# A four-layer graph network: GAT maxima in 64 short rows, PNA one-hots on another engine, a GATv2 mask made by a matmul

### Which function is being tuned?

```
# GAT: 8 heads of 16 features, with self loops
e     = leaky_relu(a_s[src] + a_d[dst], 0.2)
m     = segment_max(e, dst);  p = exp(e - m[dst])
out   = segment_sum(p / segment_sum(p, dst)[dst] * xp[src], dst)
# PNA: m = concat(h[dst], h[src]) @ W_pre + b_pre; mean, std, min and max of m by dst
# GATv2: one head
e     = leaky_relu(x_l[src] + x_r[dst], 0.2) @ att
alpha = exp(e - segment_max(e, dst)[dst]);  out = segment_sum(alpha/denom * x_l[src], dst)
```

### What does the change do?

- GAT: the scores are turned into 64 rows (head x step) of 128 slots. Two scans find the maxima within a step; TensorE brings the last values of the rows to one row, where two scans of 64 elements join them over the steps; TensorE turns the states back to columns, and a third scan of 128 slots spreads the maxima. The three parts of the destination scores are summed in PSUM by 24 matmuls per group instead of eight and two additions. The factor of the carried node is spread by a matmul. The helper class SoftmaxParts goes, and its work is written into the pass.
- GATv2: the load of the steps' first destinations goes; a matmul with a row of ones puts them on 128 partitions.
- PNA: ScalarE builds the one-hots (squared distance, then ReLU of 1 minus it) in place of VectorE's comparison; the tile registers are read behind the first scan.

```diff
 gat_pass, vector engine
+                def maxima_in_steps(k, i, b):
...
+                    V.tensor_tensor_scan(out=running[:], data0=MS[:, p, :], data1=scores, initial=-BIG,
+                                         op0=ALU.add, op1=ALU.max).then_inc(running_done, 1)
+                    dve.wait_ge(running_done, k + 1)
+                    V.tensor_tensor_scan(out=own[:, ::-1], data0=ME[:, p, ::-1], data1=running[:, ::-1], initial=-BIG,
+                                         op0=ALU.add, op1=ALU.max).then_inc(own_done, 1)
+                def over_steps(k, b):
...
+                    V.tensor_tensor_scan(out=state_f[:], data0=passed[:, b % 2, 0, :],
+                                         data1=ends_f, initial=-BIG, op0=ALU.add, op1=ALU.max).then_inc(state_done, 1)
+                    V.tensor_tensor_scan(out=state_b[:, ::-1], data0=passed[:, b % 2, 1, ::-1],
+                                         data1=ends_b[:, ::-1], initial=-BIG, op0=ALU.add, op1=ALU.max).then_inc(beyond_done, 1)
...
+                def maxima(k, b):
...
+                    V.scalar_tensor_tensor(running[:], MF[:, p, :], before, running[:], ALU.add, ALU.max).then_inc(joined, 1)
+                    dve.wait_ge(joined, k + 1)
+                    V.tensor_tensor_scan(out=CM[:, ::-1], data0=ME[:, p, ::-1], data1=running[:, ::-1], initial=beyond,
+                                         op0=ALU.add, op1=ALU.max).then_inc(cm_done, 1)
...
+                def body(k, i, b):
+                    maxima_in_steps(k, i, b)
+                    if not is_first(k):
+                        weighted_rows(k - 1, (b + 3) % 4, (0, 1))
+                        tiles = tiles_of(k - 1)
+                    over_steps(k, b)
+                    if not is_first(k):
+                        weighted_rows(k - 1, (b + 3) % 4, (2, 3))
+                    maxima(k, b)
+                    if not is_first(k):
+                        rescale(k - 1, tiles)
+                        add(k - 1, tiles, range(0, 3))
                     differences(k, b)
+                    if not is_first(k):
+                        add(k - 1, tiles, range(3, 6))
+                    factors_of_nodes(k)
                     if not is_last(k):
+                        edge_scores(k + 1, i + (b + 1) // 4, (b + 1) % 4)
+                    if not is_first(k):
+                        add(k - 1, tiles, range(6, GROUP))
 gat_pass, tensor engine
                 def body(k, i, b):
...
+                    ends_of_steps(k)
+                    if not is_first(k):
+                        sums(k - 1, b + 1, range(0, 2))
+                    states_to_steps(k)
+                    if not is_first(k):
+                        sums(k - 1, b + 1, range(2, 4))
+                    turn_maxima(k)
+                    if not is_first(k):
+                        sums(k - 1, b + 1, range(4, GROUP))
+                    spread_factors(k)
                     if not is_last(k):
+                        turn_scores(k + 1, b + 1)
+                    if not (isinstance(k, int) and k >= GROUPS - 2):
+                        destinations(k + 2, b, tiles)
 gat_pass, scalar engine
                 def body(k, i, b):
...
+                        node_slots(k + 2, i + (b + 2) // 4, (b + 2) % 4)
+                    squares(k, b, range(0, GROUP // 2))
+                    factor(k)
+                    squares(k, b, range(GROUP // 2, GROUP))
+                    weights(k, b)
+                    if not is_last(k):
+                        whole_steps(k + 1, b + 1)
+                    onehots(k, b)
 gatv2_pass
-                sp.dma_start(first[:], g["row_loc"].rearrange("(s e) -> e s", e=P)[0, :].partition_broadcast(P),
-                             allow_slow_non_contiguous=True).then_inc(whole_in, 16)
...
-                dve.wait_ge(whole_in, 32)
-                V.tensor_scalar(others[:], first[:], g["iota_col"][:], None, ALU.not_equal).then_inc(start, 1)
+                dve.wait_ge(step_nodes, 1)
+                for h in range(2):
+                    ins = V.tensor_scalar(others[:, h * SPAD // 2:(h + 1) * SPAD // 2], OUT[:, h, 0:SPAD // 2], g["iota_col"][:], None,
+                                          ALU.not_equal)
+                ins.then_inc(start, 1)
+                dve.wait_ge(whole_in, 16)
...
+                for h in range(2):
+                    ins = nc.tensor.matmul(OUT[:, h, 0:SPAD // 2], g["ones"][0:1, :], g["loc"][0:1, h * SPAD // 2:(h + 1) * SPAD // 2],
+                                           start=True, stop=True)
+                ins.then_inc(step_nodes, 1)
 moments_pass (PNA)
+                def onehots(k, b):
+                    nc.scalar.copy(LOC[:, b % 2, :], g["loc"][:, bass.ds(k * GROUP, GROUP)]).then_inc(loc_in, 1)
+                    wait_alone(act, loc_in, k + 1, stood)
+                    wait_alone(act, s_done, k, stood)
+                    for s in range(GROUP):
+                        ins = nc.scalar.activation(APART[:, s, :], g["iota_row"][:], ACT.Square, bias=LOC[:, b % 2, s:s + 1], scale=-1.0)
+                    ins.then_inc(apart_done, 1)
+                    wait_alone(act, apart_done, k + 1, stood)
+                    wait_alone(act, pair_done, PAIRS * (k - 1), stood)
+                    nc.scalar.activation(S[:, b % 2], APART[:], ACT.Relu, bias=g["ones"][:, 0:1], scale=-1.0).then_inc(s_done, 1)
                 def body(k, i, b):
+                    onehots(k, b)
                     squares(k, i, b)
...
-                    if not is_first(k):
-                        tiles = tiles_of(k - 1)
...
+                        if m == 0 and not is_first(k):
+                            tiles = tiles_of(k - 1)
                     if not is_first(k):
-                        add(k - 1, tiles, (0,))
-                    wait(dve, pair_done, PAIRS * (k - 1))
-                    V.tensor_tensor(S[:, c], *onehot_rows(NODES, g["loc"], k), ALU.is_equal).then_inc(s_done, 1)
-                    if not is_first(k):
-                        add(k - 1, tiles, (1, 2, 3))
+                        add(k - 1, tiles, range(PAIRS))
```

More of the change, by code:

```diff
@@ L882, in onehot_rows @@
             loc[:, bass.ds(k * GROUP, GROUP)].unsqueeze(2).to_broadcast([P, GROUP, P]))
[L885 to L1039, removed]
-        dve.wait_ge(self.r_done, k + 1)
-        V.tensor_scalar(self.rest[:], self.RP[:, h:h + 1], -1.0, 1.0, ALU.mult, ALU.add).then_inc(self.factor_step, 1)
-        dve.wait_ge(self.factor_step, 2 * k + 1)
-        V.tensor_scalar(self.R[:], self.RP[:, 0:h], self.rest[:], None, ALU.add).then_inc(self.factor_step, 1)
-    def tiles_of(self, dve, k):
-        if k is None:
-            return None
-        return load_tiles(self.nc, mybir.EngineType.DVE, self.g["tile_row"], k * GROUP, GROUP)
-    def accumulate(self, dve, k, tiles, between=()):
-        if k is None:
-            for work in between:
-                work()
-        else:
-            self.additions(dve, k, tiles, between)
-    def additions(self, dve, k, tiles, between):
-        V, ACC, R, h = self.nc.vector, self.ACC, self.R, self.heads
-        done = self.changes * k + 1
-        dve.wait_ge(self.factor_step, 2 * k + 2)
-        dve.wait_ge(self.acc_done, done)
-        for cols in self.scaled:
-            rows = ACC[:, bass.ds(tiles[0], 1), cols].rearrange("p o c -> p (o c)")
-            if h == 1:
-                ins = V.tensor_scalar(rows, rows, R[:], None, ALU.mult)
-            else:
-                rows = rows.rearrange("p (h f) -> p h f", h=h)
-                ins = V.tensor_tensor(rows, rows, R[:].unsqueeze(2).to_broadcast([P, h, rows.shape[2]]), ALU.mult)
-            ins.then_inc(self.acc_done, 1)
-        dve.wait_ge(self.mm_done, k + 1)
-        AC = ACC.shape[2]
-        for s, t in enumerate(tiles):
-            dst = ACC[:, bass.ds(t, 1), :].rearrange("p o c -> p (o c)")
-            dve.wait_ge(self.acc_done, done + len(self.scaled) + s)
-            V.tensor_tensor(dst, dst, self.OUT[:, s // 3, (s % 3) * AC:(s % 3 + 1) * AC], ALU.add).then_inc(self.acc_done, 1)
-            for work in between[s * len(between) // GROUP:(s + 1) * len(between) // GROUP]:
-                work()
-    def results_read(self, pe, k, last=GROUP - 1):
-        wait(pe, self.acc_done, self.changes * k + 1 - (GROUP - 1 - last) if not is_first(k) else 0)
-    def close(self, dve):
-        dve.wait_ge(self.acc_done, self.changes * GROUPS + 1)
-    def finish(self):
-        self.sem.clear()
-        for b in range(4):
-            self.g["rows_gathered"][b] += 16 * GROUP * (GROUPS // 4)
@@ new lines, in gat_pass @@
+        R = sb("R", [P, heads])
+        others = sb("others", [P, GROUPS])
+        edge = sb("edge", [1, 2, STEPS], BF16)
+        apart = sb("apart", [1, STEPS], BF16)
+        whole = sb("whole", [1, GROUPS, 2, GROUP], BF16)
+        last_of = sb("last_of", [1, GROUPS])
+        passed = sb("passed", [1, 2, 2, ROWS], BF16)
+        state_f = sb("state_f", [1, ROWS])
```

(211 more changed lines are left out.)

178 lines of the change are left out of this document (100 added, 78 removed).

### Where does the old version spend its time?

One profiled execution on the slowest core, in us unless ns is written; L12 is line 12 of the kernel. 1 busy time (PEld: TensorE's weight loads), 2 busy tenths in 40 slices (PEclk: granted clock), 3 DMA queues, 4 the chain that ended last, 5 costly groups with the idle time before them and its releaser, 6 DMA issues. The chain is left out here.

```text
span 5255.3 us, 92483 instructions
## 1 busy us (share of the span) xinstructions
PE 3348.5 (64%) x22006; PEld 2968.8 (56%) x22007; DVE 3554.5 (68%) x8468; ACT 2026.6 (39%) x4405; POOL 3341.8 (64%) x3568
## 2 busy tenths in 40 slices
PE   6666666666633333333566676667687288888886
PEld 5555555555533333333456666666655177777775
DVE  7799999999743333333577777777856166766667
ACT  2355555555310000000433333333334166666664
POOL 2466666666277777777576666666532277777774
PEclk7556566655665655556789989998898588888887
DMA  3233333333121111111355555555432933333332
GB/s 97 53 78 75 76 76 75 76 76 75 21 58 52 52 52 52 52 52 52 91 155 161 163 165 165 162 165 167 147 95 34 30 80 79 79 79 79 79 79 71
DMA packets 461811, 463.47 MB, mean 88 GB/s; under 512 B 197012, under 2 KB 363399, under 8 KB 461700
## 3 DMA queue, kind: packets, MB, share of 16 engines
q0 software_dynamic: 109184, 229.49, 18.6%
q1 hardware_dynamic: 347236, 231.14, 17.3%
q10 hardware_dynamic: 5280, 1.58, 0.1%
HBM read 328.67 MB, written 134.06 MB: 88 GB/s over the span
## 5 line engine op out<-in xcount | busy, mean ns | idle before, releaser
L875 POOL DMA_INDIRECT e_G<-dr_tab,src_idx x832 | 789.2, 949 | 484.3 <-issue 226.3
L875 POOL DMA_INDIRECT m_G<-dr_tab,src_idx x832 | 785.1, 944 | 386.9 <-issue 227.5
L875 POOL DMA_INDIRECT v_G<-dr_tab,src_idx x832 | 791.6, 951 | 345.0 <-issue 248.1
L875 POOL DMA_INDIRECT s_G<-dr_tab,src_idx x832 | 786.4, 945 | 271.8 <-issue 266.1
L1779 PE MATMUL s_OUT<-s_G,s_S 128*128 128x131 f32 x1664 | 396.5, 431 | 678.5 <-DMA s_G<-dr_tab,src_idx 650.3
L1779 PEld LDWEIGHTS s_OUT<-s_G,s_S 128*128 128x128 f32 x1664 | 367.4, 331 | 707.5 <-DMA s_G<-dr_tab,src_idx 672.8
L1748 DVE TENSOR_TENSOR ACC<-ACC,s_OUT 128x131 f32 x832 | 242.5, 291 | 676.2 <-PE s_OUT L1779 572.2
L1882 ACT COPY m_XB<-m_BK 128x512 f32<-128x512 f32 x416 | 229.1, 588 | 747.5 <-PE m_BK L1953 745.7
L1907 DVE TENSOR_TENSOR ACC<-ACC,m_OUT 128x256 f32 x832 | 346.1, 416 | 138.1 <-PE m_OUT L1970 57.7
L1275 PE MATMUL e_OUT<-e_RH,e_S 128*128 128x144 f32 x1664 | 427.6, 449 | 3.5 <-DVE e_RH L1202 2.6
L1735 ACT COPY s_G<-s_ends 128x16 f32 (+1 forms) x104 | 21.7, 210 | 1025.4 <-PE s_OUT L1779 1005.3
(11 more groups left out here) (331 smaller groups left out, 8482.0 us busy)
## 6 DMA issues: line engine op xcount, KB each, us to landing
dr_ends<-m_XB SPq DMA_DIRECT2D x416, 256.0 KB, 2.9
e_LR<-dr_row_loc SPq DMA_DIRECT2D x104, 256.0 KB
m_MS<-dr_row_start SPq DMA_DIRECT2D x104, 256.0 KB
v_LR<-dr_row_loc SPq DMA_DIRECT2D x104, 256.0 KB
e_G<-dr_tab,src_idx POOLq DMA_INDIRECT x832
s_G<-dr_tab,src_idx POOLq DMA_INDIRECT x832
m_G<-dr_tab,src_idx POOLq DMA_INDIRECT x832
v_G<-dr_tab,src_idx POOLq DMA_INDIRECT x832
```

What stands on the lines that cost most here:

```text
L875: pool.indirect_dma_start(out=out, out_offset=None, in_=table, in_offset=bass.IndirectOffsetOnAxis(ap=g["src_idx"][:, step:step + 1], axis ...
```

### What were the times without the change?

| what | value |
|---|---|
| median of three runs | 5262.88 us (5259.1 to 5267.96) |
| profiled execution, its time / its span | 5257.32 us / 5255.3 us |
| busy over the span: PE, DVE, ACT, POOL | 64%, 68%, 39%, 64% |
| 500 to 1000 us (GAT pass): DVE, POOL busy | 456.48 us, 336.96 us (356 gathers) |
| 3000 to 3600 us (PNA pass): DVE, ACT, POOL busy | 473.85, 219.82, 402.84 us (428 gathers) |
| 4500 to 5000 us (GATv2 pass): DVE, ACT, POOL busy | 348.93, 308.95, 376.75 us (400 gathers) |

### What was predicted before the run?

Three stages run one after another, so savings add; the gathers were to set the pace once VectorE was relieved. GAT 125, PNA 105 and GATv2 75 make 305 us: 5262.9 - 305 gives about 4960 us, range 4910 to 5060.

### What happened to the run time?

The edit saved 3.4% of the run time.

The changed kernel takes 5078.14 us (median of eight runs, 5077.09 to 5079.79) against 5260.72 us before: ratio 0.9655, 95% interval 0.9644 to 0.9665, or 182.6 us less. That is outside the range of the prediction (4910 to 5060 us).

What follows compares the result with a forecast made beforehand.

Steps and rivals of the forecast that it cites:

- GAT: GAT pass: shorter scans take about 3 us off VectorE's group, so the gathers set the pace, saving 125 us.
- the hops to TensorE: GAT pass: most of the added trips to TensorE are covered by adds and weighted rows put between them.
- PNA: PNA pass: one-hot (1.22 us) leaves VectorE, register read moves behind first scan; gathers take over, 105 us counted.
- GATv2: GATv2 pass: a small matmul replaces the strided load VectorE waited 78.8 us for, saving about 75 us.
- The strongest way named for the other side: GAT group 14 us by longer ping-pong, PNA 12 us by ScalarE's order: near 5570 us; chance of slower 0.03.

### Why was the prediction wrong?

The kernel came out 182.6 us faster where 305 us were forecast. The main cause of the shortfall is one step: that in the GAT pass, once VectorE's two long scans were short, GpSimd's gathers would set the pace, for 125 us off. They did not: TensorE's work between two steps of VectorE set it. The pass took 1193.1 us from first to last gather, 36.0 us more than before. With the destination scores computed by 8 matmuls instead of 24 and two more VectorE additions, and nothing else changed, the kernel takes 4919.41 us, and the GAT gathers 1051.1 us, 10.1 us per group.

- **GAT, wrong.** The sum took 3 us off VectorE and called the hops to TensorE covered by work put between them. It counted VectorE's side alone, and put the 16 matmuls that the change adds to TensorE's group at nothing. VectorE's estimate itself was sound: its busy time from 500 to 1000 us fell from 10.3 us per group (456.48 us for 356 gathers) to 7.4 (322.07 us for 346), and with the two additions put back it still kept up with the gathers. But the 24 matmuls, with a read of eight tile registers behind them, stand between the scores that TensorE turns into rows and the last values of those rows, which it brings to VectorE. The block of 24 took 3.12 us, and the gap behind it, in which TensorE reads the registers, 0.83 us on the mean; VectorE waits there 2.86 us per group, about what the shorter scans had freed. Each of the two is shown by a run: eight matmuls took 159 us off the changed kernel, until the gathers set the pace, and the read moved into another wait of TensorE took 80 us off. That the many hand-overs or ScalarE's wait for a row load set the pace is ruled out by the first of these runs, which left both as they were.
- **PNA, the size about right, the reason wrong.** 105 us were forecast, nearly all for the one-hot's 1.22 us, with the register read as a small addition; 120.4 us came. With the one-hots back on VectorE the kernel took 5075.90 us, as fast as the change. With the read back before the scan and the one-hots on ScalarE it took 5147.78 us. So the read behind the first scan alone is enough to bring the pass to the gathers' pace, and the one-hot move alone brings 55 of the 120 us (1159.8 to 1104.7). That the gathers take over was right; that the one-hot had to leave VectorE for it was not, and the size was met partly by luck. The one-hot stood where VectorE would otherwise wait for TensorE's last sums (95.6 us of such waits from 2800 to 3600 us in the changed kernel, 15.8 with the one-hots back); the read stood behind that wait, and nothing ran beside it.
- **GATv2, right.** 75 us were forecast for a wait of 78.8 us before the first group; the gathers came to 80.6 us less, and putting the strided load back cost 83.5 us. The four gather buffers do fill up (with the load in place GpSimd stood 89.0 us for a buffer at the start of the pass), and the lost time is never made up, because the gathers set the pace of the rest of the pass.

The table row on strided access under "Rules for kernel authors" in the page "DMA: Bandwidth & Descriptors" of the Trainium skill says that a load whose last dimension is not contiguous becomes one descriptor per element. The trace agrees: the removed load has 128 x 896 = 114,688 elements of two bytes, and with it alone put back the packets of the hardware queue rose from 253,364 to 368,068, by 114,704.

The strongest way named for the other side, hand-overs that stretch the GAT group to 14 us, was the right place and the wrong size: the group went from 11.1 to 11.5 us (1193.1 / 104), and by TensorE's order of work, not by the number of hand-overs. Its other half, a PNA group of 12 us by ScalarE's order, did not come: 10.0 us (1039.4 / 104).

### What carries over to other kernels?

When work is taken off the busiest engine, add up one turn of the loop through every engine in program order, not the busy time of that engine. What a change adds to another engine's queue between a producer and its waiting consumer lengthens the loop until something else, here the gathers, sets the pace; TensorE's busy share, 67% before and 84% after from 500 to 1000 us, doesn't show it. Short matmuls whose operand is chosen by a register are better counted by their number than by their columns, unless their addresses can be worked out while the engine has other work queued. Register reads belong where their engine waits anyway or has a long instruction running; the same kind of read cost 80 us in one place and nothing to be seen in another.

### What did the runs show of the hardware?

- The time of the block of matmuls for GAT's destination scores went with their number, but not because of the loading of their weights: 24 of 8 columns took 3.12 us (130 ns each), 8 of 24 columns 1.10 us (138 ns each), and the same 8 of 24 columns in the kernel before only 0.41 us, all at a granted clock of 0.50. In the trace of the first two, TensorE's instruction stream has a register operation of about 50 ns for the tile's address ahead of every matmul, and the matmuls start about 124 ns apart. In the kernel before, these eight operations lie from 704.7 to 705.7 us, while TensorE turns the scores, and the matmuls behind them start 27 ns apart:

```profile
704.72 1.87 PE L1288 MATMUL e_ET<-eye,e_SC 128*8 128x128 f32 x8
706.17 0.52 PEld L1261 LDWEIGHTS e_DP<-e_split,e_ST 128*128 128x128 bf16 x8
706.38 0.41 PE L1261 MATMUL e_DP<-e_split,e_ST 128*128 x8
```

  So the pace of the addresses, not the matmuls, most likely sets the 130 ns; no run moved the register operations alone.
- Each of these matmuls loads its own 128 columns of weights, and a record of such a load lasts 105 ns (median) at a granted clock of about half. The section "LDWEIGHTS (loading the stationary operand)" of the page "TensorE: Matmul & The Clock Gate" of the Trainium skill says that a weight load takes its columns divided by 1.2, in ns, here 107; the length of the record agrees. The eight loads above took 0.52 us together, 65 ns each, so they overlap, and the length is not what each adds to a block.
- A read of eight tile registers stops the engine when nothing runs beside it: for about 0.7 us on TensorE in the GAT pass (1.18 us where the loop's branch, 0.41 us by itself, falls into the gap too), and for about 0.7 to 1.3 us, branch and waits included, on VectorE in the PNA pass (1.12 us in one group with the read ahead of the first scan). Behind a scan of 2.35 us or in a wait nothing of it is to be seen.
- One gather of the GAT pass took 7.45 us instead of 0.95, at 185.2 us, while the two strided edge rows that the change loads and the mask loads were under way. All six runs with the new GAT pass have such a gather, and the two with the pass of before have none over 1.3 us. The later start of that pass fits it, but no run tried it alone.
